# An adaptive-norm attention layer on one core: a conv bank's two edge products become one product on 64 rows of edge positions laid out for it, and scale tables and weight pieces move

## The chip, the cores and the metric

One core of a Trainium2 chip runs the whole program in one launch. The metric is the device time of one execution in microseconds; times are compared as medians over runs.

## What is computed

x has 128 sequences of 32 rows of 512 values. A grouped convolution of it (4 groups of 8 rows, 9 taps along the 512 values, 4 zeros at either end) goes through attention with 4-bit weights, and the result is added to x. A second convolution mixed from eight kernels, and a feed-forward layer with gated low-rank parts, follow. Only the first step matters here:

```python
def cond(x, c, weight, c_weight, bias):
    out = lax.conv_general_dilated(x, weight, window_strides=(1,), padding=[(4, 4)],
                                   dimension_numbers=('NCH', 'OIH', 'NCH'), feature_group_count=4)
    ctx = jnp.einsum('nd,od->no', c, c_weight)
    return out + ctx[:, :, None] + bias[None, :, None]

x = x + attn(cond(x, cond_128, fside_S_0), ...)
x = x + ffn(cond2(x, ...))
```

## The kernel before

`layer` has two parts with a barrier between them: `prepare_and_convolve`, to which everything here belongs, and `attention_and_ffn`.

**The convolution as products.** x is loaded transposed into `xT`, which lies in the places of the accumulator `accT`: on the 128 partitions stand 8 rows of a group by 16 neighbouring positions of the 512, and the columns are the 128 sequences. There are 16 tiles of 512 KB, one for each `k` (a quarter, 128 positions, in eight blocks `j` of 16) and group `g`. A *unit* is one (k, g), in the order k outer, g inner; each unit is two *banks* `n` of 64 positions. `conv(n)` fills one PSUM bank, shape 128 sequences by 8 output rows by 64 positions, with float32 products whose stationary side is a block of x and whose moving side is a part of `band`, the taps laid out as a banded table of 24 positions (L323). Four blocks belong to the bank. The 4 positions at either end also need the last block of the stretch to the left (L328) and the first block of the stretch to the right (L332): these are the *edge products*, 128 rows and 32 columns each. At the left end of k = 0 and the right end of k = 3 there is nothing to add, so 8 of the 32 banks have one edge product and 24 have two. The right edge of an odd bank lies in the next quarter, so `conv` of odd n waits for `x_loaded[k + 1][g]` as well.

**Around it.** TensorE's order is written out: conv(n), then turn(n - 2), four transposes of the finished half unit (L344), with small products of the second convolution's mixing weights between them (L361, L367, L370, the latter two on 8 rows). VectorE adds the context to bank n (`add_ctx`, L384, which frees one of three PSUM banks), splits bank n - 3 into a high and a low half precision part (`low`, L389), and fits smaller jobs between: `agg_lows`, `f_lows` (splits of the feed-forward weight pieces, odd n from 13 to 27) and `tables(m)`, ten steps that make mask, scales, reciprocals and ratios, on even n from 12 to 30. ScalarE makes the high parts (L477). GpSimd decodes the first head's weight pieces and its rotation tables.

**SP's queue** issues all transfers: parameters, band, x in the order (0,0), (1,0), (0,1), (1,1), ... for the first two quarters, kernels and tables, the other x, then code pieces and weight pieces. `load_f(m)` brings weight piece m to `f_src`; ScalarE and VectorE split it into `f_hl`; `store_f(m)` writes it out.

Of the kernel before, what the change touches and what calls it, by code (L numbers as in the profile page):

```python
# [6 lines left out]
F16 = mybir.dt.float16  # L7
# [7 lines left out]
P = 128  # L15
B, S, D = 128, 32, 512
# [3 lines left out]
KT = D // P  # L20
# [3 lines left out]
NKV, RF, HD = 8, 4, 128  # L24
NT = D // P

ROWS, K_ROW = RF + NT + 1, RF + NT
# [128 lines left out]
def prepare_and_convolve(nc, c, a, bank, accT, hT, w, rows):  # L156
# [7 lines left out]
    def sb(name, shape, dt=F32):  # L164
        return c.enter_context(nc.sbuf_tensor(name, shape, dt))

    def sem(name):
        return c.enter_context(nc.semaphore(name))

    def sems(name, n):  # L170
        return [sem(f"{name}{m}") for m in range(n)]
# [4 lines left out]

    xT = accT[:].rearrange("p n t -> p (n t)").rearrange("p (k g j b) -> p k g j b", k=KT, g=CGROUPS, j=BLOCKS)
    band = sb("band", [P, CGROUPS, CG, LT])
    h_f = sb("h_f", [P, 2, CG, P])
    params = sb("params", [P, a["params"].shape[1]])  # L180
    at = 0
# [10 lines left out]
    stat = sb("stat", [P, 4])  # L192
    agg_sb = sb("agg_sb", [P, S * S + S])
    mask_f = sb("mask_f", [P, S])
    recips = sb("recips", [P, NKV, ROWS, KT])
    agg_hl = sb("agg_hl", [P, 2, S * S], F16)
    f_src = sb("f_src", [P, 2, 512])
    f_hl = sb("f_hl", [P, 2, 2, 512], F16)

    params_loaded = sem("params_loaded")  # L200
    kern_loaded = sem("kern_loaded")
    ident_loaded = sem("ident_loaded")
    band_loaded = sem("band_loaded")
    x_loaded = [sems(f"x_loaded{k}", CGROUPS) for k in range(KT)]
    tables_loaded = sem("tables_loaded")
    ctx_psum = sem("ctx_psum")
    ctx_added = sem("ctx_added")
# [44 lines left out]
    @block.sync  # L252
    def _(sp):
        def load_x(k, g):
            sp.dma_start(xT[:, k, g], a["xT"][:, k, g]).then_inc(x_loaded[k][g], 16)

        sp.dma_start(params[:], a["params"]).then_inc(params_loaded, 16)
        sp.dma_start(band[:], a["band"]).then_inc(band_loaded, 16)
        load_x(0, 0)
        sp.dma_start(w.ident[:], a["ident"]).then_inc(ident_loaded, 16)  # L260
        load_x(1, 0)
        load_x(0, 1)
        load_x(1, 1)
        sp.dma_start(kern[:], a["kern"]).then_inc(kern_loaded, 16)
        for g in range(2, CGROUPS):
            for k in range(2):
                load_x(k, g)
        for dst, src in ((w.scales, a["scales"]), (w.cos2, a["cos2"]), (w.sin2, a["sin2"]), (mask_f, a["mask"])):
            sp.dma_start(dst[:], src).then_inc(tables_loaded, 16)
        for k in range(2, KT):  # L270
            for g in range(CGROUPS):
                load_x(k, g)

        def load_f(m):
            src, _, parts, cols = f_pieces[m]
            if m >= 2:
                sp.wait_ge(f_low, m - 1)
            sp.dma_start(f_src[parts, m % 2, 0:cols], src).then_inc(f_loaded[m % 2], 16)

        def store_f(m):  # L280
            _, dst, parts, cols = f_pieces[m]
            sp.wait_ge(f_low, m + 1)
            sp.dma_start(dst, f_hl[parts, m % 2, :, 0:cols]).then_inc(f_stored[m % 2], 16)

        for j in range(2):
            w.load_piece(sp, a, 0, j)
            load_f(j)
        sp.wait_ge(agg_done, 3)
        sp.dma_start(rows.aggb, agg_sb[:, S * S:]).then_inc(agg_stored, 16)
        sp.wait_ge(agg_low, 2)  # L290
        sp.dma_start(rows.aggw, agg_hl[:]).then_inc(agg_stored, 16)
        for j in range(2, PIECES):
            w.load_piece(sp, a, 0, j)
            store_f(j - 2)
            load_f(j)
        for m in range(PIECES - 2, len(f_pieces)):
            store_f(m)
            if m + 2 < len(f_pieces):
                load_f(m + 2)
        sp.wait_ge(agg_stored, 32)  # L300
        for m in range(2):
            sp.wait_ge(f_stored[m], 16 * len(f_pieces) // 2)

    @block.tensor
    def _(pe):
        def conv(n):

            k, g = unit(n // 2)
            j0 = n % 2 * 4
            if n < 2:  # L310
                pe.wait_ge(band_loaded, 16)
            if n % 2 == 0:
                pe.wait_ge(x_loaded[k][g], 16)
            elif k < KT - 1:
                pe.wait_ge(x_loaded[k + 1][g], 16)
            if n >= 3:
                pe.wait_ge(h_added, n - 2)
            out = bank[n % 3].rearrange("p (s l) -> p s l", s=CG)
            for j in range(4):

                lo, hi = max(LB * j - PAD, 0), min(LB * j - PAD + LT, HALF)
                m0 = lo - (LB * j - PAD)
                pe.matmul(out[:, :, lo:hi], xT[:, k, g, j0 + j], band[:, g, :, m0:m0 + hi - lo], start=j == 0, stop=False,  # L323
                          skip_group_check=True)
            mm = None
            if n % 2 or k:
                kk, jj = (k, j0 - 1) if j0 else (k - 1, BLOCKS - 1)
                mm = pe.matmul(out[:, :, 0:PAD], xT[:, kk, g, jj], band[:, g, :, LT - PAD:LT], start=False,  # L328
                               stop=n % 2 == 1 and k == KT - 1, skip_group_check=True)
            if n % 2 == 0 or k < KT - 1:  # L330
                kk, jj = (k, j0 + 4) if j0 == 0 else (k + 1, 0)
                mm = pe.matmul(out[:, :, HALF - PAD:HALF], xT[:, kk, g, jj], band[:, g, :, 0:PAD], start=False, stop=True,  # L332
                               skip_group_check=True)
            mm.then_inc(conv_psum, 1)

        def turn(t):
            u, half = t // 2, t % 2
            if t == 0:
                pe.wait_ge(ident_loaded, 16)
            pe.wait_ge(h_added, 2 * u + 2)  # L340
            if t >= 3:
                pe.wait_ge(hT_ready, t - 2)
            for s in range(4):
                mm = pe.transpose(bank[3 + t % 3][:, s * P:(s + 1) * P], h_f[:, u % 2, 4 * half + s], w.ident[:])  # L344
            mm.then_inc(hT_psum, 1)

        pe.wait_ge(params_loaded, 16)
        pe.matmul(bank[6][:, 0:S], cond_T, cw_T, start=True, stop=True).then_inc(ctx_psum, 1)
        pe.matmul(bank[7][:, 0:B], w0, cond_T, start=True, stop=True).then_inc(hid_psum, 1)
        pe.wait_ge(ctx_added, 1)  # L350
        pe.wait_ge(hid_done, 1)
        pe.matmul(bank[6][:, 0:B], w1, hid[:, 0], start=True, stop=True).then_inc(hid_psum, 1)
        pe.wait_ge(hid_done, 2)
        pe.matmul(bank[7][:, 0:COND_K], hid[:, 1], w2, start=True, stop=True).then_inc(att_psum, 1)
        for n in range(2 * UNITS):
            conv(n)
            if n >= 2:
                turn(n - 2)
            if n == 3:
                pe.wait_ge(att_step, 5)  # L360
                pe.transpose(bank[6][0:COND_K, 0:B], att[:], w.ident[:]).then_inc(att_T_psum, 1)  # L361
            if n in (4, 5):
                if n == 4:
                    pe.wait_ge(kern_loaded, 16)
                    pe.wait_ge(att_T_done, 1)
                m = n - 4
                pe.matmul(bank[7 - m], att_T[:], kern[:, 512 * m:512 * (m + 1)], start=True, stop=True).then_inc(agg_psum, 1)  # L367
            if n == 6:
                pe.wait_ge(agg_done, 1)
                pe.matmul(bank[7][:, 0:S], att_T[:], kern[:, S * S:], start=True, stop=True).then_inc(agg_psum, 1)  # L370
        turn(2 * UNITS - 2)
        turn(2 * UNITS - 1)

    @block.vector
    def _(dve):
# [69 lines left out]
        for n in range(2 * UNITS):  # L445
            add_ctx(n)
            if n >= 3:
                low(n - 3)
            if n == 3:
                dve.wait_ge(att_T_psum, 1)  # L450
                dve.tensor_copy(att_T[:], bank[6][0:COND_K, 0:B]).then_inc(att_T_done, 1)
            if n in (5, 6):
                m = n - 5
                dve.wait_ge(agg_psum, m + 1)
                dve.tensor_copy(agg_sb[:, 512 * m:512 * (m + 1)], bank[7 - m]).then_inc(agg_done, 1)
            if n == 7:
                dve.wait_ge(agg_psum, 3)
                dve.tensor_copy(agg_sb[:, S * S:], bank[7][:, 0:S]).then_inc(agg_done, 1)
            if n in (10, 11):
                agg_lows(n - 10)  # L460
            if n >= 12 and n % 2 == 0:
                tables(n // 2 - 6)
            if 13 <= n < 13 + 2 * len(f_pieces) and n % 2:
                f_lows((n - 13) // 2)
        for t in range(2 * UNITS - 3, 2 * UNITS):
# [1248 lines left out]
```

## Time and profile before

| | |
|---|---|
| median of 3 runs | 1641.54 us (1641.47 to 1641.69) |
| the profiled execution, its own time | 1641.25 us |
| its span in the trace | 1639.5 us |
| TensorE busy, share of the span | 98% |
| VectorE, ScalarE, GpSimd | 85%, 76%, 69% |

The span runs from the first to the last instruction of the profiled execution; its own time holds what lies around it as well. A busy TensorE counts matmuls that overlap and whose ends are modelled, so 98% says that it rarely stands still, not that it runs at its peak. In the views, PE is TensorE's products, PEld its weight loads, DVE VectorE, ACT ScalarE, POOL GpSimd, SP the engine that issues transfers; a bracket at the end of a row tells how long the engine stood idle before it and what ended that.

### The profile page before, as it was taken

The numbers are of one execution on the slowest core, as the hardware profiler recorded it, in microseconds if no ns is written. First come the engines' busy times: TensorE is split into PE (matmuls) and PEld (weight loads), VectorE is DVE, ScalarE is ACT, GpSimd is POOL, SyncE is SP. The second block draws the span as 40 slices with busy tenths as digits, with TensorE's granted clock in tenths as the row PEclk, the third lists the DMA queues.
The fourth block names the chain that finished last, engine by engine and source line by source line (L and its number), as shares of the span: only waits on it lengthen the run. The fifth ranks groups of instructions, "written<-read, shape, count | busy, mean of one in ns | idle before, by whom it ended". The sixth has DMA issues, their size and how long they took to land.

```text
span 1639.5 us, 37703 instructions
## 1 busy us (share of the span) xinstructions
PE 1602.0 (98%) x14847; PEld 889.6 (54%) x14848; DVE 1397.5 (85%) x2174; ACT 1252.2 (76%) x2158; POOL 1130.9 (69%) x942
## 2 busy tenths in 40 slices
PE   8979999999999999999999999999999999899998
PEld 8945555555555554555455555555555555566665
DVE  5868888888888888888888888888888888878887
ACT  2468888888888888888888888888888888632222
POOL 1168777877787778777877787778777787633332
PEclk9999999999999999999999999999999999999999
DMA  7400010001000100010001000100000003022221
GB/s 292 130 23 27 14 33 2 27 15 34 1 27 15 34 1 27 15 34 2 27 14 34 1 27 14 34 1 28 15 1 27 25 6 87 27 74 82 78 83 47
DMA packets 32173, 60.83 MB, mean 37 GB/s; under 512 B 11496, under 2 KB 14120, under 8 KB 31744
## 3 DMA queue, kind: packets, MB, share of 16 engines
q1 hardware_dynamic: 32000, 58.42, 11.1%
q8 instruction: 121, 1.98, 0.5%
q14 instruction: 52, 0.43, 0.1%
HBM read 47.46 MB, written 10.95 MB: 36 GB/s over the span
## 4 chain that ended last, share of the span: by engine, by line
PE 66%; DVE 16%; POOL 7%; issue 5%; ACT 1%; DVEq 0%; POOLq 0%
PE banks L816 17%; PE banks L731 16%; PE banks L756 10%; DVE q_sin L1077 8%; PE banks L872 5%; PE banks L745 5%; DVE accT L1140 4%; PE banks L775 4%; PE banks L801 3%; PE banks L893 2%; PE banks L857 2%; DVE pT L1126 2%; POOL q_f L1343 2%; POOL k_f L1328 1%; PE banks L843 1%
## 5 line engine op out<-in xcount | busy, mean ns | idle before, releaser
L731 PE MATMUL banks<-hT,w_q 128*128 128x512 f16 x2048 | 546.7, 379 | 8.9 <-DVE q_sin L1077 5.2
L1466 ACT ACTIVATE banks<-banks,ratios 128x512 f32<-128x512 f32 x768 | 503.4, 664 | 60.8 <-PE banks L731 52.0
L816 PE MATMUL banks<-o_hl,w_o 128*128 128x512 f16 x2048 | 544.1, 380 | 3.5 <-ACT banks L1476 1.7
L1476 ACT ACTIVATE banks<-banks,ratios 128x512 f32<-128x512 f32 x768 | 481.6, 660 | 42.9 <-PE banks L816 40.3
L1343 POOL TENSOR_TENSOR q_f<-q_f,q_sin 128x1024 f32<-128x1024 f32 x128 | 301.4, 2355 | 78.7 <-DVE q_sin L1077 78.7
L816 PEld LDWEIGHTS banks<-o_hl,w_o 128*128 128x128 f16 x2048 | 180.3, 98 | 263.3 <-issue 35.0
L1077 DVE TENSOR_TENSOR q_sin<-banks,rope_q 64x1024 f32<-64x1024 f32 x256 | 312.7, 1222 | 8.2 <-POOL q_f L1343 2.6
L731 PEld LDWEIGHTS banks<-hT,w_q 128*128 128x128 f16 x2048 | 188.8, 98 | 237.7 <-ACT banks L1466 34.2
L756 PE MATMUL banks<-w_v,hT 128*128 128x128 f16 x3072 | 192.9, 219 | 0.0
L1068 DVE TENSOR_SCALAR banks<-banks,ratios 128x512 f32<-128x512 f32 x192 | 145.1, 755 | 53.7 <-PE banks L745 53.7
L756 PEld LDWEIGHTS banks<-w_v,hT 128*128 128x128 f16 x3072 | 177.0, 98 | 21.7
L1077 DVE TENSOR_TENSOR q_f<-banks,rope_q 128x1024 f32<-128x1024 f32 x128 | 155.5, 1215 | 23.4 <-PE banks L731 23.4
L1328 POOL TENSOR_TENSOR k_f<-k_f,rope_k 64x512 f32<-64x512 f32 x128 | 162.6, 1270 | 14.5 <-POOL q_f L1343 10.7
L1140 DVE SCALAR_TENSOR_TENSOR accT<-banks,scales,accT 128x512 f32<-128x512 f32 x224 | 158.0, 746 | 12.5 <-PE banks L816 4.9
L1131 DVE TENSOR_TENSOR o_hl<-banks,o_hl 128x512 f16<-128x512 f32 x256 | 159.1, 683 | 1.9
L1481 ACT ACTIVATE o_hl<-banks 128x512 f16<-128x512 f32 x256 | 132.3, 602 | 26.5 <-PE banks L801 26.2
L745 PE MATMUL banks<-hT,w_k 128*128 128x512 f16 x512 | 152.3, 379 | 0.0
L1347 POOL TENSOR_TENSOR sc<-sc,stats 128x512 f32<-128x512 f32 x64 | 67.0, 1047 | 112.8 <-DVE stats L1111 112.8
L1098 DVE STREAM_TRANSPOSE sc<-banks 128x512 f32<-128x512 f32 x64 | 45.9, 717 | 74.1 <-PE banks L775 74.1
L1412 POOL TENSOR_TENSOR w_q<-hT,w_q 128x512 f16<-128x512 f32 x32 | 37.1, 1159 | 75.7 <-ACT w_q L1496 75.7
L1361 POOL CAST pT_hl<-pT 128x512 f16<-128x512 f32 x64 | 39.0, 610 | 71.3 <-DVE pT L1126 71.3
L872 PE MATMUL banks<-hT,w_o 128*128 128x512 f16 x384 | 88.2, 379 | 0.0
(122 smaller groups left out, 1945.1 us busy)
## 6 DMA issues: line engine op xcount, KB each, us to landing
codes<-in_codes SPq DMA_DIRECT2D x40, 512.0 KB, 3.7
accT<-in_xT SPq DMA_DIRECT2D x16, 512.0 KB, 9.5
hT<-in_x SPq DMA_DIRECT2D x32, 256.0 KB, 2.9
out<-codes SPq DMA_DIRECT2D x32, 256.0 KB, 2.0
v_s<-in_v_scales SPq DMA_DIRECT2D x8, 256.0 KB, 4.5
hT<-aggb_rows SPq DMA_DIRECT2D x1, 2048.0 KB, 7.0
f_src<-in_base_T SPq DMA_DIRECT2D x4, 256.0 KB, 9.3
base_rows<-f_hl SPq DMA_DIRECT2D x4, 256.0 KB, 3.3
```

The lines of the kernel that those rows point to most:

```text
L731: mm = pe.matmul(banks[:, tile], w.q[:, n[2], kt * RF * HD + tile * HD:kt * RF * HD + (tile + 1) * HD], hT[:, n[1], kt, hp], start=kt == 0 ...
L745: mm = pe.matmul(kv_bank, w.k[:, n[2], kt * HD:(kt + 1) * HD], hT[:, n[1], kt, hp], start=kt == 0 and hp == 0, stop=hp == 1, skip_group_ch ...
L756: mm = pe.matmul(kv_bank[:, j * HD:(j + 1) * HD], hT[:, n[1], kt, hp, j * P:(j + 1) * P], w.v[:, n[2], wp, kt * HD:(kt + 1) * HD], start=m ...
L816: mm = pe.matmul(o_bank(tile), w.o[:, p[2], h * D + tile * P:h * D + (tile + 1) * P], o_hl[:, op, h], start=h == 0 and op == 0, stop=op == ...
L872: pe.matmul(base_bank(t), y_hl[:, t % 2, yp, k * P:(k + 1) * P], base[:, wp, k], start=i == 0, stop=False, skip_group_check=True)
L1077: return dve.tensor_tensor(dst.rearrange("p t (b s) -> p t b s", s=S), q, t, ALU.mult)
L1131: dve.tensor_tensor(lo, pv_bank(p, b).rearrange("p (j h q) -> p j h q", h=RF, q=S), hi, ALU.subtract).then_inc(out_ready[b], 1)
L1140: ins = dve.scalar_tensor_tensor(out=dst, in0=o_bank(tile), scalar=last, in1=dst, op0=ALU.mult, op1=ALU.add)
L1328: ins = pool.tensor_tensor(by_s(k_f[64 * h:64 * (h + 1), 1]), by_s(k_f[src, 0]), table(w.rope_k[:, n[2], 1], src), ALU.mult)
L1343: pool.tensor_tensor(q, q, q_sin[:], ALU.add).then_inc(q_ready[pair], 1)
L1466: act.activation(banks[:, tile], banks[:, tile], ACT.Copy, scale=w.ratios[:, n[0], tile, kt:kt + 1]).then_inc(q_scaled[tile], 1)
L1476: act.activation(o_bank(tile), o_bank(tile), ACT.Copy, scale=w.ratios[:, p[0], RF + tile, h:h + 1]).then_inc(o_scaled[tile], 1)
```

## The change

Both edge products of a bank become one. The four positions to the left and the four to the right of each stretch of 64 are laid out in memory beforehand as an array of their own, `edges`: for each bank 8 rows x 2 sides x 4 positions = 64 partitions, even banks on partitions 0 to 63 and odd banks on 64 to 127. `edge_band` holds the matching taps, 64 partitions by 64 columns (8 output rows x 2 ends x 4 positions). One product of 64 rows adds both ends; at the outer ends of the 512 positions `edges` holds zeros, so every bank has exactly one such product. Loads change: five more, and x comes in the order of the units; `conv` no longer waits for the next quarter.

Three buffers move into places of x that are no longer read: `f_src`, `f_hl` and `recips` lie in the tiles (0,0), (0,1) and (0,2) of `xT`. The first two weight pieces therefore wait on SP until the first two banks are done. The ten steps of `tables` stand on even n from 6 to 24.

```diff
+    edges = sb("edges", [P, KT, CGROUPS, B])
+    edge_band = sb("edge_band", [P, CGROUPS, CG * 2 * PAD])
...
-    recips = sb("recips", [P, NKV, ROWS, KT])
     agg_hl = sb("agg_hl", [P, 2, S * S], F16)
-    f_src = sb("f_src", [P, 2, 512])
-    f_hl = sb("f_hl", [P, 2, 2, 512], F16)
+
+    x_done = [xT[:, 0, g].rearrange("p j b -> p (j b)") for g in range(CGROUPS)]
+    f_src = x_done[0].rearrange("p (n d) -> p n d", n=2)
+    f_hl = x_done[1].bitcast(F16).rearrange("p (n h d) -> p n h d", n=2, h=2)
+    recips = x_done[2][:, 0:NKV * ROWS * KT].rearrange("p (g r k) -> p g r k", g=NKV, r=ROWS)
...
+        def load_edges(k):
+            sp.dma_start(edges[:, k], a["edges"][:, k]).then_inc(edges_loaded[k], 16)
+
         sp.dma_start(band[:], a["band"]).then_inc(band_loaded, 16)
         load_x(0, 0)
+        sp.dma_start(edge_band[:], a["edge_band"]).then_inc(edge_band_loaded, 16)
+        load_edges(0)
         sp.dma_start(w.ident[:], a["ident"]).then_inc(ident_loaded, 16)
-        load_x(1, 0)
-        load_x(0, 1)
-        load_x(1, 1)
+        for g in range(1, CGROUPS):
+            load_x(0, g)
         sp.dma_start(kern[:], a["kern"]).then_inc(kern_loaded, 16)
-        for g in range(2, CGROUPS):
-            for k in range(2):
-                load_x(k, g)
         for dst, src in ((w.scales, a["scales"]), (w.cos2, a["cos2"]), (w.sin2, a["sin2"]), (mask_f, a["mask"])):
             sp.dma_start(dst[:], src).then_inc(tables_loaded, 16)
-        for k in range(2, KT):
+        for k in range(1, KT):
+            load_edges(k)
             for g in range(CGROUPS):
                 load_x(k, g)
 
@@ load_f
             if m >= 2:
                 sp.wait_ge(f_low, m - 1)
+            else:
+
+                sp.wait_ge(conv_psum, 2)
             sp.dma_start(f_src[parts, m % 2, 0:cols], src).then_inc(f_loaded[m % 2], 16)
@@ conv
             if n % 2 == 0:
                 pe.wait_ge(x_loaded[k][g], 16)
-            elif k < KT - 1:
-                pe.wait_ge(x_loaded[k + 1][g], 16)
...
-            mm = None
-            if n % 2 or k:
-                kk, jj = (k, j0 - 1) if j0 else (k - 1, BLOCKS - 1)
-                mm = pe.matmul(out[:, :, 0:PAD], xT[:, kk, g, jj], band[:, g, :, LT - PAD:LT], start=False,
-                               stop=n % 2 == 1 and k == KT - 1, skip_group_check=True)
-            if n % 2 == 0 or k < KT - 1:
-                kk, jj = (k, j0 + 4) if j0 == 0 else (k + 1, 0)
-                mm = pe.matmul(out[:, :, HALF - PAD:HALF], xT[:, kk, g, jj], band[:, g, :, 0:PAD], start=False, stop=True,
-                               skip_group_check=True)
+            if n == 0:
+                pe.wait_ge(edge_band_loaded, 16)
+            if g == 0 and n % 2 == 0:
+                pe.wait_ge(edges_loaded[k], 16)
+            rows = slice(64 * (n % 2), 64 * (n % 2) + 64)
+            both_ends = bank[n % 3].rearrange("p (s e l) -> p s e l", s=CG, l=PAD)[:, :, 0:HALF // PAD:HALF // PAD - 1]
+            mm = pe.matmul(both_ends, edges[rows, k, g], edge_band[rows, g], start=False, stop=True, skip_group_check=True)
             mm.then_inc(conv_psum, 1)
@@ the vector engine's loop over n
-            if n >= 12 and n % 2 == 0:
-                tables(n // 2 - 6)
+            if 6 <= n < 26 and n % 2 == 0:
+                tables(n // 2 - 3)
@@ the arrays in memory
+    edge_band = np.zeros((2, CG, 2, PAD, CGROUPS, CG, 2, PAD), np.float32)
+    for e in range(PAD):
+        for o in range(e + 1):
+            edge_band[:, :, 0, e, :, :, 0, o] = taps[..., e - o]
+        for o in range(e, PAD):
+            edge_band[:, :, 1, e, :, :, 1, o] = taps[..., TAPS - 1 + e - o]
...
+    edges = edges.reshape(B, CGROUPS, CG, KT, 2, 2, PAD).transpose(4, 2, 5, 6, 3, 1, 0).reshape(P, KT, CGROUPS, B)
```

## Rows read from the trace of the kernel before

**Rows 1.** The head of the page: the span and its instructions.
```profile
span 1639.5 us, 37703 instructions
```

**Rows 2.** Busy time by stretch: us of it, per engine, PEclk granted, DMA share, GB/s.
```profile
7.10:13.40 6.30, 6.23 (x23) 6.26 (x24) 1.78 (x8) 0.76 (x2) 0.00 (x0) 1.00 1.02 397
...
25.80:62.40 36.60, 36.60 (x290) 36.56 (x290) 30.25 (x53) 15.37 (x26) 9.61 (x13) 1.00 0.59 189
...
62.40:75.20 12.80, 12.80 (x101) 12.80 (x100) 11.75 (x20) 4.82 (x8) 0.00 (x0) 1.00 0.26 75
```

**Rows 3.** Weight loads in order: start, us, line, tiles, shapes, count, idle before.
```profile
24.68 0.33 PEld L332 LDWEIGHTS banks<-band,accT 128*128 128x128 f32 x2
24.84 0.51 PEld L344 LDWEIGHTS banks<-ident,h_f 128*128 128x128 f32 x4
25.51 0.29 PEld L370 LDWEIGHTS banks<-kern,att_T 8*128 8x128 f32 x2 [0.17 <-issue]
25.85 1.22 PEld L323 LDWEIGHTS banks<-band,accT 128*128 128x128 f32 x8
27.01 0.33 PEld L328 LDWEIGHTS banks<-band,accT 128*128 128x128 f32 x2
...
27.40 0.51 PEld L344 LDWEIGHTS banks<-ident,h_f 128*128 128x128 f32 x4
27.87 1.22 PEld L323 LDWEIGHTS banks<-band,accT 128*128 128x128 f32 x8
...
29.90 1.22 PEld L323 LDWEIGHTS banks<-band,accT 128*128 128x128 f32 x8
```

**Rows 4.** Weight loads in order, late banks and the last transposes.
```profile
66.23 1.22 PEld L323 LDWEIGHTS banks<-band,accT 128*128 128x128 f32 x8
...
68.04 1.22 PEld L323 LDWEIGHTS banks<-band,accT 128*128 128x128 f32 x8
...
76.30 0.20 PEld L344 LDWEIGHTS banks<-ident,h_f 128*128 128x128 f32 x2 [0.55 <-DVE h_f L384]
```

**Rows 5.** Groups by line and shape, preparing stage, one of the edge lines.
```profile
L328 PE MATMUL banks<-band,accT 128*128 128x32 f32 x56 | 8.7, 238 | 0.0
```

**Rows 6.** Weight loads in order around three products of other heights or widths.
```profile
17.07 0.09 PEld L361 LDWEIGHTS banks<-ident,att 128*8 128x8 f32 x1
17.18 1.22 PEld L323 LDWEIGHTS banks<-band,accT 128*128 128x128 f32 x8
...
19.18 0.29 PEld L367 LDWEIGHTS banks<-kern,att_T 8*128 8x128 f32 x2 [0.17 <-issue]
20.24 1.22 PEld L323 LDWEIGHTS banks<-band,accT 128*128 128x128 f32 x8 [0.76 <-issue]
...
808.54 0.33 PEld L816 LDWEIGHTS banks<-o_hl,w_o 128*128 128x128 f16 x3 [0.20 <-issue]
```

**Rows 7.** Weight loads in order, the first two banks.
```profile
9.38 0.60 PEld L332 LDWEIGHTS banks<-band,accT 128*128 128x128 f32 x2
9.86 2.37 PEld L323 LDWEIGHTS banks<-band,accT 128*128 128x128 f32 x8
12.16 0.60 PEld L328 LDWEIGHTS banks<-band,accT 128*128 128x128 f32 x2
13.07 1.39 PEld L323 LDWEIGHTS banks<-band,accT 128*128 128x128 f32 x8
```

**Rows 8.** VectorE in order of time, one bank with a weight piece.
```profile
56.14 0.69 DVE L384 TENSOR_TENSOR h_f<-banks,ctx_sb 128x512 f32<-128x512 f32 x1 [0.38 <-PE banks L332]
56.75 0.68 DVE L389 TENSOR_TENSOR hT<-banks,hT 128x512 f16<-128x512 f32 x1
57.35 0.67 DVE L439 SCALAR_TENSOR_TENSOR f_hl<-f_src,f_hl 128x504 f16<-128x504 f32 x1
```

**Rows 9.** The line that issues x: ns min/median/max, first and last start; landing.
```profile
L255 SPq DMA_DIRECT2D accT<-in_xT x16: 432/448/1483, 1.6 to 14.5; - x16
...
DMA to landing us min/median/max: 5.4/9.5/13.8
```

More of the change, by code:

```diff
@@ L204, in prepare_and_convolve @@
     x_loaded = [sems(f"x_loaded{k}", CGROUPS) for k in range(KT)]
+    edge_band_loaded = sem("edge_band_loaded")
+    edges_loaded = sems("edges_loaded", KT)
     tables_loaded = sem("tables_loaded")
@@ L1680 @@
         band[:, at, :, :, at:at + TAPS] = taps[..., ::-1]
+    edge_band = np.zeros((2, CG, 2, PAD, CGROUPS, CG, 2, PAD), np.float32)
[4 more added lines that the diff above has]
+            edge_band[:, :, 1, e, :, :, 1, o] = taps[..., TAPS - 1 + e - o]
+    x_wide = np.pad(i["x"].reshape(B, CGROUPS, CG, D), ((0, 0), (0, 0), (0, 0), (PAD, PAD)))
+    firsts = np.arange(0, D, 64)
+    edges = np.stack([x_wide[..., firsts[:, None] + np.arange(PAD)], x_wide[..., firsts[:, None] + 64 + PAD + np.arange(PAD)]], axis=-2)
+    edges = edges.reshape(B, CGROUPS, CG, KT, 2, 2, PAD).transpose(4, 2, 5, 6, 3, 1, 0).reshape(P, KT, CGROUPS, B)
     t, s = np.arange(S)[:, None], np.arange(S)[None, :]
@@ L1685 @@
         "band": band.reshape(P, CGROUPS, CG, LT),
+        "edges": edges,
+        "edge_band": edge_band.reshape(P, CGROUPS, CG * 2 * PAD),
         "params": np.concatenate([
```

## The prediction

> **What bounds the kernel now.** I read the head of the page first, then a table of busy time by stretch, then TensorE's weight loads in order of time inside one stretch, and VectorE's rows last.
>
> The profiled execution spans 1639.5 us [rows 1]; its own time is 1641.25, so 1.75 us lie around the span. The change touches only the preparing stage. Attention starts after a barrier behind it, with the same instructions and data as before. So the question is by how much that stage's end moves, and the move counts one to one.
>
> Inside the stage the table by stretch shows TensorE busy 36.60 us of 36.60, then 12.80 of 12.80, with VectorE at 30.25 and 11.75 [rows 2]. The reader should see that nothing else ends last there: the banks of the convolution follow each other at TensorE's own pace. The weight loads give that pace. Each bank is eight passes over the band (L323; a float32 product takes two passes), one or two edge products (L328, L332) and four transposes (L344). A bank with two edge products runs from 27.87 to 29.90, 2.03 us [rows 3]; one with a single edge product from 66.23 to 68.04, 1.81 us [rows 4], which I round with its neighbours to 1.80. So a second full-height edge product is worth 0.23 us.
>
> Why so much for 32 columns? The transposes' four loads follow at about 0.12 us each (27.40 to 27.87 [rows 3]), and an edge product of two passes costs two such loads: it is bound by its loads, not by its columns. The eight band passes hold 1408 columns (two passes each of 160, 192, 192 and 160) in 1.16 us (25.85 to 27.01 [rows 3]): 0.82 ns a column. 64 columns need 0.053 us a pass, still under one load. So making the product wider is free by itself.
>
> **The change part by part.** *Fewer products.* Each of the two edge lines has 56 passes (the row of one stands [rows 5]), so there are 56 products: 24 banks with two and 8 with one; afterwards 32 banks have one. If the new product cost what a full-height one does, 24 x 0.23 = 5.5 us would go.
>
> *Fewer rows.* The new product has 64 rows and stands between products of 128. The trace has no product of 64 rows. It has narrower ones, and they are dear. The 8-row product at 25.51 stands between transposes and the next bank's band: from the transposes' first load (24.84) to the band's first (25.85) are 1.01 us, where 0.47 are usual (27.40 to 27.87) [rows 3]. So this two-pass product of 32 columns costs 0.54 us, 0.31 more than a full-height edge product. The rows show where: 0.17 us of idle loader ahead of it, for which no wait is shown ("issue"), and behind it the band's load comes only when the product is through, where usually the next load runs below the product before it. Its twin with 512 columns shows the same: idle 0.17 ahead, 0.76 behind [rows 6]. I read this as the array emptying on both sides of a product of another height. A product of 32 array columns in attention leaves such a gap behind it too, 0.20 at 808.54 [rows 6]. Against it stands the transpose to 8 array columns at 17.07: the band's load follows 0.11 us later without a gap [rows 6]. So not every small shape does it.
>
> The Trainium skill (TensorEngine Tiling (Array Packing), Key Properties under Tiling Modes) says that changing the tiling mode drains TensorE, and it lists 64 rows as a mode beside 128 and 32. The trace agrees for 8 rows (the 0.17 us gap); no run here shows 64. By the rule the sum would be the loss worked out below, and without it the gain of the first rival.
>
> Whether 64 rows behave as 8 do is the one open choice. Bounds for a bank with the new product: from below 1.80 - 0.23 = 1.57, the product for nothing; at a full-height price 1.80; at the 8-row price 1.80 - 0.23 + 0.54 = 2.11. From above: the edge product that leaves may be worth only the 0.16 between its own first load and the transposes' (24.68 to 24.84 [rows 3]), since its first load runs below the last band pass; and 32 more columns in the last pass, and a band pass of 160 columns to empty in place of a 128-column transpose, add 2 x 32 x 0.82 ns = 0.05. That gives 1.80 - 0.16 + 0.54 + 0.05 = 2.23. I take the 8-row price, since of all rows that one is nearest (same type, passes and neighbours), and 2.17, the middle of 2.11 and 2.23.
>
> *Sum over the banks.* Of the warm banks with transposes and a next band behind them, 23 have two edge products and change by 2.17 - 2.03 = +0.14, 6 have one and change by 2.17 - 1.80 = +0.37: 3.2 + 2.2 = +5.4 us. In the first two banks the loads take about twice as long, as at 1.2 instead of 2.4 GHz, though the granted clock's column reads 1.00 there [rows 2]: one edge product takes 0.48 (9.38 to 9.86), two take 0.91 (12.16 to 13.07) [rows 7], against 0.16 and 0.39 later. I double their terms, 0.74 + 0.28, less some of the second, as that bank ends where the fast stretch begins: +0.8. The last bank is followed by a wait for VectorE of 0.55 [rows 4], so only what its product itself ends later counts, about +0.3. Together +6.5 us. With 2.11 it is 23 x 0.08 + 6 x 0.31 + 0.7 = +4.4; with 2.23 it is 23 x 0.20 + 6 x 0.43 + 1.4 = +8.6.
>
> *Moved tables.* Ten VectorE operations go from banks 12 to 30 to banks 6 to 24. VectorE's work in a bank with a weight piece is 0.61 + 0.60 + 0.67 = 1.88 us by the starts [rows 8], under 2.17, so it stays hidden below TensorE. The heaviest, bank 10, gets a piece and a table both and runs over by less than one operation, which three banks of PSUM cover; uncovered, 0.7 us once. At the end nothing is won: the last bank's addition waits for TensorE.
>
> *Transfers.* Edges and their band are 4 x 256 + 128 KB, 1.15 MB in five issues more on SP's queue, 2.9 us at the 397 GB/s of the early stretch [rows 2]. x lands 9.5 us after issue (median [rows 9]); a 512 KB tile takes 1.3 us to move and lasts for two banks, over 4 us. So x stays ahead, the more as a bank no longer needs the next 128 positions' tile. For bank 0 the first x tile lands at 1.6 + 5.4 = 7.0 [rows 9], the 384 KB of edges 1.0 us behind it at 8.0, ahead of 9.38, where they are wanted. The codes, behind x, land 2.9 us later; GpSimd has nothing left to do from 62.4 on [rows 2], so that is hidden. The first two weight pieces now wait on SP for bank 1, whose products end near 13 us, while SP is busy issuing x until 14.5 [rows 9]: the wait is over when SP comes to it, and nothing queues behind it. Price: nothing; uncovered, the 1.0 us of the edges at bank 0.
>
> *Places shared with x.* No copy is added, and each place is written after its x tile was last read: nothing.
>
> **The rivals.** *64 rows do not empty the array* (12 in 100). Every bank takes 1.80 us: 23 x 0.23 go, and some 0.43 in the slow bank 1, 5.7 us in all. VectorE's 1.88 then stands above TensorE's pace in eight banks and gives back up to 0.6, say 0.3: 1641.54 - 5.4 = 1636.1. For it: the 8-column transpose, and that 64 is nearer to 128. It decides from where the switch costs under 0.2 us a bank.
>
> *Half the price* (5 in 100): only entering or only leaving empties the array. The product costs about 0.23 + 0.15, a bank 1.95: -23 x 0.08 + 6 x 0.15 + 0.4 = -0.5, so 1641.0, no change. The gaps on both sides of two narrow products speak against it.
>
> *A second loss on top* (2 in 100): the slow stretch lasts longer, as the first banks are sparser. Each us of it costs half a us; four would make 1650.
>
> **How the numbers follow.** The forecast has 81 in 100. +6.5 on 1641.25 is 1647.75 for the profiled execution, which lies 0.29 under the runs' median, 1641.54; so 1648.0. From +4.4 to +8.6 is 1645.9 to 1650.1; one more us to either side for the early banks gives 1645.0 to 1651.0, which with the last rival holds some 82 in 100. What a measurement can tell from no change is about 0.2%, 3.3 us, and every case of the forecast lies beyond it. So slower 0.83 (81 + 2), same 0.05, faster 0.12.
>
> **What would show it.** In the changed trace: 64-row loads with an idle gap of 0.1 to 0.2 us ahead ("issue"), and another ahead of the transposes; warm banks evenly 2.17 us apart; the last transposes near 83 us in place of 76.30 [rows 4]; VectorE waiting longer for TensorE. If the loads run on without gaps and banks follow at 1.80, the step on 64 rows is wrong, and the time falls by some 5 us. If the gaps are there but shorter, a size is off. If bank 0 waits for edges, or codes hold GpSimd beyond the banks, the transfers were wrong.

## The result, and the profile after

Six runs of the changed kernel have a median of 1647.49 us (1646.75 to 1651.36), six of the kernel before, taken between them, 1641.76 (1641.47 to 1642.13). The ratio is 1.0038, with an interval of 1.0028 to 1.0048: slower by 5.7 us, where +6.5 was forecast. The profiled execution took 1648.56 us with a span of 1646.8; it is one of the slower of the six, so its sum is made by itself below.

TensorE's weight loads in order of time, a warm bank of the changed kernel and the start of the next (start, us, line, tiles, shapes, count, idle before); they answer to [rows 3, 4]:

```profile
62.20 1.22 PEld L334 LDWEIGHTS banks<-band,accT 128*128 128x128 f32 x8
63.59 0.29 PEld L342 LDWEIGHTS banks<-edge_band,edges 64*128 64x128 f32 x2 [0.17 <-issue]
63.95 0.42 PEld L353 LDWEIGHTS banks<-ident,h_f 128*128 128x128 f32 x4
64.34 1.22 PEld L334 LDWEIGHTS banks<-band,accT 128*128 128x128 f32 x8
```

The bank lasts from 62.20 to 64.34, 2.14 us, and the 18 from bank 13 to bank 30 take 38.60 together, 2.145 each (second row of the stretches below), against 2.03 with two full-height edge products and 1.81 with one [rows 3, 4]. The 64-row loads have 0.17 us of idle loader ahead of them, put down to "issue", exactly as the 8-row ones had. Behind them no idle is shown, but nothing overlaps either: the transposes' first load comes 0.36 us after the product's first, where it came 0.16 after a full-height one (24.68 to 24.84 [rows 3]).

The loads of the edge product's line as a group (ns min/median/max), which answer to [rows 5], and two of the waits of the preparing stage (engine, line, waited for: us, times, longest):

```profile
L342 PEld LDWEIGHTS banks<-edge_band,edges x64: 182/186/330, 10.1 to 80.9; 64*128 64x128 f32 x64
```

```profile
DVE h_f L393 <- PE banks L342: 21.6, 27, 2.4
...
PEld banks L342 <- issue: 5.7, 32, 0.3
```

A load of 64 rows takes 186 ns; one of 128 rows of the line that it replaces takes 190. Half the rows make no shorter load. All 32 products show the gap, 5.7 us in sum, and VectorE, which waited 16.2 us for the edge products before, waits 21.6: TensorE still sets the pace.

The stretches of banks 7 to 11 and 13 to 30, without bank 12, which lies between them (us, then busy time of PE, PEld, DVE, ACT, POOL, granted clock, DMA share, GB/s), which answer to [rows 2], with the start of attention below them:

```profile
27.45:38.17 10.72, 10.72 (x70) 9.52 (x70) 7.93 (x14) 3.71 (x6) 4.39 (x6) 1.00 0.70 270
40.75:79.35 38.60, 38.60 (x254) 34.30 (x253) 31.86 (x54) 14.70 (x25) 4.88 (x7) 1.00 0.48 147
```

```profile
80.00:85.00 5.00, 3.10 (x21) 2.20 (x20) 3.62 (x6) 2.05 (x4) 0.00 (x0) 0.97 0.01 3
84.90:88.30 3.40, 3.34 (x9) 1.25 (x10) 0.59 (x1) 1.32 (x2) 0.00 (x0) 0.53 0.63 183
```

TensorE is busy throughout the stretches of the banks. But two things in this execution are no part of the banks' price. First, between the two stretches bank 12 took 2.58 us. The rows of all engines in order of time:

```profile
36.80 1.15 POOL L138 TENSOR_TENSOR w_v<-w_f,w_v 128x512 f16<-128x512 f32 x1
...
36.95 1.55 DVE L441 SCALAR_TENSOR_TENSOR agg_hl<-agg_sb,agg_hl 128x512 f16<-128x512 f32 x1
...
38.04 1.37 POOL L144 TENSOR_SCALAR w_q<-codes 128x1024 f16<-128x1024 int32 x1
...
38.42 1.29 DVE L423 TENSOR_TENSOR accT<-scales 128x288 f32<-128x288 f32 x1
...
40.36 0.42 PEld L353 LDWEIGHTS banks<-ident,h_f 128*128 128x128 f32 x4 [0.50 <-DVE h_f L393]
...
40.83 0.68 DVE L441 SCALAR_TENSOR_TENSOR agg_hl<-agg_sb,agg_hl 128x512 f16<-128x512 f32 x1
```

VectorE's split took 1.55 us and a step of the tables 1.29, each beside a GpSimd operation; the same split without one takes 0.68 (40.83), and the step took 0.45 before. TensorE's transposes then waited 0.50 us for VectorE, which made the bank 0.44 longer than its neighbours. GpSimd is there because the codes land later: it starts at 33.40, where it started at 29.67 before.

Second, the granted clock fell to 0.53 from about 84.9 to 88.3, attention's first products. The loads of those products, changed kernel, and then the same ones of the kernel before:

```profile
84.93 0.13 PEld L740 LDWEIGHTS banks<-hT,w_q 128*128 128x128 f16 x2 [1.89 <-issue]
85.34 0.15 PEld L740 LDWEIGHTS banks<-hT,w_q 128*128 128x128 f16 x1 [0.28 <-issue]
...
88.86 0.10 PEld L754 LDWEIGHTS banks<-hT,w_k 128*128 128x128 f16 x1
```

```profile
79.26 0.56 PEld L731 LDWEIGHTS banks<-hT,w_q 128*128 128x128 f16 x4 [1.89 <-issue]
...
81.67 0.31 PEld L745 LDWEIGHTS banks<-hT,w_k 128*128 128x128 f16 x2
```

Attention starts 5.67 us later (84.93 for 79.26), but its thirteenth load, the last row of either view, is 7.19 later (88.86 for 81.67), and the span ends 7.3 later. The pause of 1.89 us ahead of it was there before too, and there the clock stayed at 1.00. In this execution it fell once more, to 0.51 from 98.3 to 101.8; that cost next to nothing, as VectorE's work is 7.2 us later both ahead of it and behind it.

So the +7.3 us of this span are: bank 0 starts 0.36 later (7.50 for 7.14); the first two banks +0.17; banks 2 to 30 +4.91, of which 0.44 is VectorE's wait; behind the last band +0.23; together +5.67. The clock's fall adds 1.54, the rest of the kernel 0.1.

### The profile page after: what moved, and what is told of

It is laid out like the page before. It is cut to its first block, busy times and chain, and to the rows that moved or that the text cites. A ratio compares the mean times of both kernels' runs of the same rounds, so it can differ in the third digit from the quotient of the medians.

```text
span 1646.8 us, 37602 instructions
## 1 busy us (share of the span) xinstructions
PE 1610.4 (98%) x14800; PEld 888.3 (54%) x14800; DVE 1399.1 (85%) x2174; ACT 1251.1 (76%) x2158; POOL 1131.7 (69%) x942
## 4 chain that ended last, share of the span: by engine, by line
PE 65%; DVE 16%; POOL 7%; issue 5%; ACT 1%; DVEq 0%; POOLq 0%
PE banks L825 17%; PE banks L740 16%; PE banks L765 9%; DVE q_sin L1086 8%; PE banks L881 5%; PE banks L754 5%; DVE accT L1149 4%; PE banks L784 4%; PE banks L810 3%; PE banks L902 2%; PE banks L866 2%; DVE pT L1135 2%; POOL q_f L1352 2%; POOL k_f L1337 1%; PE banks L852 1%
```

## The experiments

Each edit is made to the changed kernel. The kernel before, run beside them, had medians of 1641.67 and 1641.91, and 1642.17 in a single run.

**Full height.** The product takes all 128 rows; the band has zero taps for the 64 rows that belong to the other bank. Loads, columns, order and transfers are otherwise those of the change, but for 128 KB more of band.

```
-    edge_band = sb("edge_band", [P, CGROUPS, CG * 2 * PAD])
+    edge_band = sb("edge_band", [P, 2, CGROUPS, CG * 2 * PAD])
-            mm = pe.matmul(both_ends, edges[rows, k, g], edge_band[rows, g], ...)
+            mm = pe.matmul(both_ends, edges[:, k, g], edge_band[:, n % 2, g], ...)
```

> The edge product takes all 128 rows of its tile: the 64 rows that belong to the other bank meet zero taps, so the result is the same; columns, strided output and transfers stay as in the changed kernel (the tap array grows by 128 KB). If the height is the cause (the array empties between products of 128 and of 64 rows), the gaps of 0.17 us ahead of the product go, banks follow at 1.80 us in place of 2.14, and against the kernel before 24 x 0.23 = 5.5 us are won, less 0.3 to 1.0 for VectorE (1.88 us in banks with a weight piece) and about 0.4 for the later first x tile: 1637 us. If the form is the cause (the output strided to both ends, 64 columns, tensors of their own), the gaps stay and the time stays near 1647.

Measured: 1638.78 us (1635.62 to 1639.79), ratio to the kernel before 0.9982 (0.9973 to 0.9991). Its loads in order of time:

```profile
61.06 1.22 PEld L334 LDWEIGHTS banks<-band,accT 128*128 128x128 f32 x8
62.23 0.33 PEld L341 LDWEIGHTS banks<-edge_band,edges 128*128 128x128 f32 x2
62.42 0.48 PEld L352 LDWEIGHTS banks<-ident,h_f 128*128 128x128 f32 x4
62.87 1.22 PEld L334 LDWEIGHTS banks<-band,accT 128*128 128x128 f32 x8
```

No gap, 1.81 us a bank: 64 columns are free, and the loss comes with the height. (Only bank 0 of this execution has a gap, 0.39 us; its band started early, at 6.93, and the edges, issued at 2.6, took 7.0 or more to land.) Step by step against the changed kernel's rows above: from the band's first load to the product's 1.17 us in place of 1.39, from there to the transposes' 0.19 in place of 0.36, from there to the next band 0.45 in place of 0.39; in all 0.33 to 0.34. But the time fell by 2.9 us, less than 23 x 0.22 = 5.1. The trace shows two places where the rest went. The first stands in the waits, and in the loads of one of the banks concerned:

```profile
ACT accT L495 <- DMA accT<-in_base_T: 7.1, 3, 4.6
```

```profile
51.63 0.42 PEld L352 LDWEIGHTS banks<-ident,h_f 128*128 128x128 f32 x4 [1.35 <-DVE h_f L392]
```

ScalarE waits for weight pieces, its work for the banks stands behind that, VectorE's behind ScalarE's, and TensorE's at the end: banks 16, 19 and 20 took 1.93, 2.33 and 3.24 us, together 2.1 more than at 1.81. With banks this short a transfer that was covered is no longer so.

The second lies far behind the stage. The stage ends 3.78 us earlier than before, but the span is only 2.0 shorter. Four products on `accT` (L838, L830 in the kernel before) start 3.40 earlier at 1402.22 (1405.62 before), the next but one of their kind only 1.96 earlier at 1409.82 (1411.78), and between them the granted clock stood at half, where the kernel before had 1.00 (columns as in the stretches above):

```profile
1404.90:1408.30 3.40, 3.28 (x23) 1.79 (x25) 0.78 (x2) 2.44 (x5) 2.62 (x3) 0.52 0.32 121
```

**96 rows.** Even banks use rows 0 to 95 (the upper 32 on zero taps), odd banks the 64 rows of the change, so one run holds both.

```
+            rows = slice(64, 128) if n % 2 else slice(0, 96)
+            mm = pe.matmul(both_ends, edges[rows, k, g], edge_band[rows, n % 2, g], ...)
```

> Even banks' edge products on 96 rows (32 of them on zero taps), odd banks' on 64 as in the changed kernel; same result. If only a height that puts the array into another arrangement costs (128 and 64 are such, 96 runs as 128), even banks take 1.80 and odd ones 2.14: 16 x 0.34 = 5.5 us less than the changed kernel, about 1641.5. If any height other than 128 costs, the gaps stay at every bank, 1647.

Measured: 1641.51 us, one run. Its loads in order of time, an even bank and an odd one:

```profile
60.07 1.22 PEld L334 LDWEIGHTS banks<-band,accT 128*128 128x128 f32 x8
61.24 0.33 PEld L342 LDWEIGHTS banks<-edge_band,edges 96*128 96x128 f32 x2
61.43 0.47 PEld L353 LDWEIGHTS banks<-ident,h_f 128*128 128x128 f32 x4
61.88 1.22 PEld L334 LDWEIGHTS banks<-band,accT 128*128 128x128 f32 x8
63.27 0.29 PEld L342 LDWEIGHTS banks<-edge_band,edges 64*128 64x128 f32 x2 [0.17 <-issue]
63.63 0.42 PEld L353 LDWEIGHTS banks<-ident,h_f 128*128 128x128 f32 x4
64.02 1.06 PEld L334 LDWEIGHTS banks<-band,accT 128*128 128x128 f32 x7
```

The even bank takes 1.81 us, without a gap, the odd one 2.14 with it. So it isn't enough that the height differs: 96 rows run on among 128 as if they were 128.

**Two narrow products.** A second 64-row product, on zero taps, directly behind the first.

```
+            for again in range(2):
+                mm = pe.matmul(both_ends, edges[rows, k, g], edge_band[rows, again, g], start=False, stop=again == 1, ...)
```

> The changed kernel with a second 64-row product right behind the first, on zero taps, so that it adds nothing to the result. If the price lies in changing height, it is paid once on each side and the second product adds its two loads, 0.22 us a bank: 32 x 0.22 = 7 us, about 1654. If each 64-row product is dear by itself, it adds 0.34 to 0.54 a bank, 11 to 17 us: 1658 to 1664.

Measured: 1659.92 us, one run. Its loads:

```profile
61.91 1.22 PEld L334 LDWEIGHTS banks<-band,accT 128*128 128x128 f32 x8
63.30 0.52 PEld L343 LDWEIGHTS banks<-edge_band,edges 64*128 64x128 f32 x4 [0.17 <-issue]
63.89 0.42 PEld L355 LDWEIGHTS banks<-ident,h_f 128*128 128x128 f32 x4
64.27 0.90 PEld L334 LDWEIGHTS banks<-band,accT 128*128 128x128 f32 x6
```

A bank takes 2.36 us, 0.22 more than with one, which is what a second full-height product cost before; and the gap is there once. The price belongs to the change of height, not to each narrow product. The time as a whole rose by more than these banks give: the slow stretch at the start, which ends at 12 to 13 us in the changed kernel, lasted here until bank 3, at about 22.5. The bands of banks 2, 3 and 4:

```profile
15.09 2.31 PEld L334 LDWEIGHTS banks<-band,accT 128*128 128x128 f32 x8
...
19.48 2.36 PEld L334 LDWEIGHTS banks<-band,accT 128*128 128x128 f32 x8
...
23.38 1.22 PEld L334 LDWEIGHTS banks<-band,accT 128*128 128x128 f32 x8
```

Eight band loads take 2.3 us up to there and 1.22 behind it. From the start of bank 0 to that of bank 4 are 15.66 us (7.72 to 23.38), where the changed kernel's first profile has 10.49 (7.50 to 17.99); four second products at the warm price of 0.22 account for 0.9 of the difference and the longer slow stretch for the other 4.3, although the granted clock's column reads 1.00 all through it. Near 1426 us the clock fell as in the full-height run, for another 1.5. So the time alone, which lies in the range of the other case, would have misled; the banks' rows decide. The slow stretch is the third rival's mechanism, in a kernel that it was not forecast for; the one run does not tell whether it comes each time.

**Tables in their old banks.** Only the scale tables go back to bank 12 and on.

```
-            if 6 <= n < 26 and n % 2 == 0:
-                tables(n // 2 - 3)
+            if n >= 12 and n % 2 == 0:
+                tables(n // 2 - 6)
```

> The changed kernel with the ten steps of the tables back on banks 12 to 30. In the changed kernel bank 10's step (1.29 us) and split (1.55 us) made TensorE wait 0.50 us for VectorE. If the moved step is to blame, that wait goes and the stage ends 0.4 to 0.5 us earlier: 1646.6 where the clock stays up. If the split alone is to blame, which now meets GpSimd's decoding, a wait of about 0.2 stays. If it costs nothing, the stage ends as before.

Measured: 1651.35 us (1647.62 to 1651.65), ratio 1.0056 (1.0043 to 1.0070); a further single run, below, gave 1645.95. In the profiled execution (1647.62) the wait in bank 12 is gone, the stage ends 4.54 us later than before, and attention begins at half clock. But the changed kernel's own further executions have no wait in bank 12 either, and the five times overlap with those of the changed kernel. What the tables' move is worth is not shown; it lies below the spread.

**Full height and four places for weight pieces.** The first experiment, with four places in place of two for the pieces on their way in, each loaded two pieces earlier.

```
-    f_src = x_done[0].rearrange("p (n d) -> p n d", n=2)
-    f_loaded = sems("f_loaded", 2)
+    f_src = [x_done[t][:, 512 * n:512 * (n + 1)] for t in (0, 3) for n in range(2)]
+    f_loaded = sems("f_loaded", 4)
-            if m >= 2:
-                sp.wait_ge(f_low, m - 1)
+            if m >= 4:
+                sp.wait_ge(f_low, m - 3)
...
-                load_f(m + 2)
+                load_f(m + 4)
```

> The full-height product with four places for incoming weight pieces instead of two (the two more in another finished tile of x), loaded two pieces further ahead. With full-height products alone, banks 19 and 20 stretched by 0.52 and 1.43 us because ScalarE waited 4.6 us for a weight piece and VectorE and TensorE waited behind it. If that is the cause, all banks from 8 on take 1.81 us and the stage ends 2 us earlier: 1636.8. If ScalarE or VectorE had been too slow by themselves at this pace, the stretch stays or moves to other banks: 1638.8.

Measured: 1638.63 us (1635.29 to 1640.97), ratio 0.9978 (0.9969 to 0.9987). Banks 16, 19 and 20 now take 1.81 us, so the wait for weight pieces was what stretched them. Yet the stage ends no earlier (attention starts at 75.44, against 75.48 in the first experiment's profile). Three other things took their place in the profiled execution: bank 0 started 1.18 us later (8.11 for 6.93), bank 22 took 2.51 us as it waited for VectorE, whose split took 1.54 us beside GpSimd, and behind the stage attention's first products ran at half clock:

```profile
55.21 0.42 PEld L354 LDWEIGHTS banks<-ident,h_f 128*128 128x128 f32 x4 [0.62 <-DVE h_f L394]
```

```profile
75.40:78.80 3.40, 3.33 (x8) 1.20 (x9) 0.57 (x1) 1.32 (x2) 0.00 (x0) 0.50 0.58 175
```

Over the first experiment nothing is won that these runs can tell. Both beat both kernels: 0.2% under the kernel before, 0.5% under the changed one.

**TensorE busy behind the last transposes.** Two further products, whose result nobody reads, ahead of the pause at attention's start.

```
+        for _ in range(2):
+            pe.matmul(bank[0], w.ident[:], h_f[:, 0, 0:4].rearrange("p s l -> p (s l)"), start=True, stop=True)
```

> The changed kernel with two products more at the end of the stage (identity against 512 columns that lie there, into a free bank, read by nobody), in the 1.7 us in which TensorE stands idle before the barrier. In the changed kernel's profile the granted clock stood at half from 84.7 to 88.1 us, over attention's first products, and cost 1.5 us. If idleness just before the barrier lets it fall there, it stays up now, the first products take 216 ns instead of 430, and runs gather near 1647.0. If the banks' thinner work is to blame or it comes by chance, runs still reach from 1647 to 1651.

Measured: 1647.76 us (1646.46, 1646.64, 1647.76, 1650.04, 1652.31), ratio 1.0045 (1.0032 to 1.0059). The pause is 1.10 us in place of 1.89, and the times scatter as before. That the idle time sets the late runs off is not supported; but the pause was shortened and not removed. And the run of 1650.04 had a mean granted clock of 1.000, so a fall of the clock that this record shows isn't behind all of them. The record does not show every slow stretch: it reads 1.00 at the start too, where loads take twice as long.

**The changed kernel again.** The same kernel in five runs, and then twice more in single runs, with a run of the late tables between them.

> The changed kernel once more, beside the others on the same chip: 1647.0 where the granted clock stays up over attention's first products, 1648.6 and more where it does not; banks at 2.14 us.

> One more look at the changed kernel, whose runs lie at 1646.3 to 1647.2 or at 1647.8 to 1652. If what a later run has more is the granted clock falling over attention's first products, its profile shows the stage's end where the early runs have it (about 84.2 us) and the loss behind it, as the first profile did (1.5 us). If the loss comes in the stage (waits for transfers, VectorE held up beside GpSimd), the stage ends later by it.

> A look at the kernel with the tables back on banks 12 to 30, three of whose five runs lay at 1651.4 to 1651.7 and the profiled one at 1647.6. The same two readings: a loss of 4 us in a late run stands behind the stage's end, with the clock at half, or inside the stage.

> As the other look at the changed kernel: an early run (1647) ends the stage near 84.2 us with the clock up, a late one shows where its excess stands.

Measured: 1646.98 us (1646.30 to 1651.95), ratio 1.0041 (1.0028 to 1.0055); then 1645.59, with late tables 1645.95, and 1646.17, beside 1642.17 for the kernel before. The stage ends 4.86, 4.17, 4.52 and 4.75 us later than before in these four profiled executions (the third is that with late tables), and the clock stays up in all. All four lie at 1645.6 to 1646.3, among the shortest, so they can't show where a late run loses its time. The windows at attention's start of the last one:

```profile
79.00:84.00 5.00, 3.14 (x20) 2.21 (x19) 3.71 (x6) 2.13 (x4) 0.00 (x0) 1.00 0.01 3
84.00:87.40 3.40, 3.35 (x16) 1.59 (x17) 0.89 (x2) 2.67 (x5) 0.00 (x0) 1.00 0.59 187
```

TensorE's busy time ahead of the pause is the same (3.14 of 5.00, against 3.10), and yet the clock stays at 1.00 here. Its early banks:

```profile
7.58 2.31 PEld L334 LDWEIGHTS banks<-band,accT 128*128 128x128 f32 x8 [0.73 <-issue]
10.22 0.50 PEld L342 LDWEIGHTS banks<-edge_band,edges 64*128 64x128 f32 x2 [0.33 <-issue]
10.84 1.75 PEld L334 LDWEIGHTS banks<-band,accT 128*128 128x128 f32 x8
12.76 0.29 PEld L342 LDWEIGHTS banks<-edge_band,edges 64*128 64x128 f32 x2 [0.17 <-issue]
13.12 1.22 PEld L334 LDWEIGHTS banks<-band,accT 128*128 128x128 f32 x8
```

Bank 0 takes 3.26 us, 0.54 more than before (9.86 - 7.14 = 2.72 [rows 7]), and bank 1 2.28, 0.93 less (13.07 - 9.86 = 3.21): its loads become fast inside its band, at about 12 us, where before they were slow through its edge products, up to 13.07. The sum of this execution: start +0.44, banks 0 and 1 -0.39, bank 2 +0.17, banks 3 to 30 +4.31 (23 x 0.115 + 5 x 0.34 = 4.35), the end +0.23, together +4.8, and its span is 4.9 longer.

## Why the prediction was right, step by step

*TensorE's loads set the pace, and 64 columns are free.* Right: TensorE is busy without a break through the warm banks, and the full-height product with 64 columns costs no more than one with 32 did, 1.81 us a bank.

*64 rows behave as 8 do.* Right, and the step that decides the sign. The gap of 0.17 us ahead is that of [rows 3]; full height removes it, 96 rows don't have it, and two narrow products in a row have it once. The Trainium skill (TensorEngine Tiling (Array Packing), Key Properties under Tiling Modes) says that a change of tiling mode drains TensorE; the trace agrees for 64 rows among 128, and the run with 96 rows, which is no mode of its list, shows no drain.

*2.17 us a bank.* Measured 2.145, inside 2.11 to 2.23 and below the middle: what leaves is worth a little more, or the emptying a little less, than I split between the bounds. Over 29 banks that is 0.7 us. The prediction looked for a second idle gap ahead of the transposes; there is none in the rows. The loss behind the product is a load that no longer runs below it.

*Early banks, +0.8.* The term that was mis-sized: +0.17 and -0.39 in the two executions above, and -0.73 to +0.10 in the five other profiled ones with these banks. I doubled the price because loads are slow there, and left out that the slow stretch need not end where it had: it ended inside or right behind the band of bank 1, and the edge products that were slow before are fast now. Bank 0's later start (0.36 and 0.44) is not in the sum at all. It is where the first x tile lands, and it scatters between executions (6.88 to 8.11 over the kernels run here, one value of 7.14 for the kernel before), so it can't be laid on the change.

*The end, +0.3.* Measured +0.23.

*Tables and transfers, nothing.* Bank 0 does not wait for edges: the gap ahead of its edge product is the one that all have, twice as long while loads are. The codes' 3.7 us later are hidden for GpSimd. But not for VectorE in each execution: GpSimd's work now falls beside the split and the tables, and once this cost TensorE 0.44 us. The prediction had bounded such an overrun at 0.7 and taken nothing; that stands for the other profiled executions of the changed kernel. The runs don't separate the tables' part in it from the codes'.

*The sum.* +6.5 was forecast; the stage moved by 5.67 in the first profiled execution and by 4.2 to 4.9 in four later ones of the changed stage. In the last of these (+4.75) banks 2 to 30 gave 0.9 less than forecast and the first two banks 1.2 less, and bank 0's start 0.4 more. So the mechanism was right and the sum too large, and that the measured move of 5.7 came within 0.8 of the forecast is in part luck: some executions lose 1.5 us or more behind the stage, which the sum did not have. The profiles show two places where the clock fell to half and cost 1.4 to 1.7 us each: attention's first products (the changed kernel, late tables, four places) and near 1406 or 1426 us (full height, two narrow products). The late runs of 1650 to 1652 us are not profiled, and what makes them stays open: two such falls would be the right size for some, and a longer slow stretch at the start, which cost 4.3 us with two narrow products while the clock's record read 1.00, for one like that of 1650.04 (two products more). No run shows either in them.

*The rivals.* That 64 rows don't empty the array is refuted; the full-height runs show about what that would have given, a median of 1638.8 (1635.6 to 1639.8) in place of 1636.1. In the profiled one weight pieces held the banks up for 2.1 us, and the clock's fall near 1406 us took 1.4. Half the price is refuted too: a bank costs 0.34 more than at full height, where that rival had 0.15 and the forecast 0.37. A longer slow stretch did not come in the changed kernel's profiled executions, though it did with two narrow products.

## What to carry to other kernels

A lone product of few rows among full-height ones is not cheap: fill it up with zero rows to 128 (or to 96, here) before counting its columns, and save loads, not rows. When products are bound by their loads, merging two saves one product's loads, and here the wider product cost nothing as long as its height brought no gap: the same merge at full height was worth 0.2%, at half height it cost 0.4%. And when the bound stage gets shorter, look again at each transfer and each VectorE operation that was hidden below it.

## What the runs showed of the hardware

- The switch from 128 rows to 64 and back is paid once, with one narrow product between or with two: 0.17 us of idle loader ahead of them, 0.33 where loads took twice as long, and behind them loads that don't overlap. Together 0.33 to 0.34 us for a product of two passes.
- A weight load takes 186 ns with 64 rows and 190 with 128.
- Two VectorE operations, of 512 and 288 columns, took 1.55 and 1.29 us beside GpSimd in place of 0.68 and 0.45: about the rest of GpSimd's operation (36.80 + 1.15 = 37.95) and then their own time. The Trainium skill (SBUF — State Buffer, SBUF: two separate sides) calls the port pair that the two share an exclusive lock; these rows agree. In another execution the same pair took only 0.92 and 0.86, and the GpSimd operation between them took longer instead (0.95 for 0.61).
- Behind a pause of 1.89 us with about the same work ahead of it, the clock fell to half over attention's first products in some executions (0.53 and 0.50 in the windows) and stayed at 1.00 in others.
